# Retention front by token halves, and experts 3 to 9 with their gelu written back to PSUM

## The chip, the cores and the metric

One core of a Trainium2 chip runs the whole program as one launch. The metric is device microseconds of that core. TensorE is called PE, VectorE DVE, ScalarE ACT, GpSimd POOL, and SyncE (which issues most transfers) SP.

## The reference, cut to what matters

Two transformer layers on T = 32 x 17 = 544 tokens of width 128. Layer 0: patch embedding, layer norm, retention over 8 heads of 16, layer norm, a mixture of 2 shared and 8 routed gelu experts. Layer 1: talking-heads attention and a 32-expert mixture; the change leaves it alone. The parts that the change touches:

```python
q, k, v = (einsum('bhsd,hde->bhse', x, w) for w in (wq, wk, wv))   # complex weights
scores = einsum('bhse,bhte->bhst', q, k) * decay_mask
y = einsum('bhst,bhte->bhse', scores, v).real
yn = (y - mean(y)) * rsqrt(var(y) + 1e-5) * gn_scale + gn_bias     # per head of 16
g = (x @ w1).real
h = x + ((g * sigmoid(g)) * yn) @ w2                                # real part
xt = layernorm(h)
probs = softmax(xt @ gate_w.T + gate_b); weights of the best 2 of 8
ffn = sum over experts: weight[e] * (gelu(xt @ w1[e].T + b1[e]) @ w2[e].T + b2[e])
```

## The kernel before, in words

The 544 tokens are worked in G = 5 groups (four of 119 = 7 images of 17, one of 68) wherever tokens lie on partitions, and in two halves of 272 columns wherever they lie on columns. Each engine runs its own hand-written list in order, and semaphores join them; an instruction that waits holds all behind it on its engine.

*Retention.* PE projects keys and queries in six 128-row blocks (`w_proj`, both halves each, two bank pairs in turn); ACT takes blocks 0, 2, 4 and DVE blocks 1, 3, 5 out of PSUM (L554 to L558, L786 to L790). Then, per group: `scores`, the product with the decay mask on DVE (`decayed`, L801), `values_gates` (values and gate input, copied by ACT at L565 with a Tanh at L566), `retain`, `centre` (subtracts the head mean by a matmul), ACT's squares (L582), DVE's sum of them (`head_var`, L811), POOL's power of -0.5 (`head_rstd`, L473), three products and sums on DVE (`gate_heads`, `scale_heads`, `offset_heads`), a turn and `retention_out` on PE, the residual and layer norm (`retained`, `stats`, `aggregate`, `variance`), again a power on POOL (`rstd`, L425), `normalise`, a turn on PE, ACT's copy to `xT`, and DVE's split of it in a rounded part and the rest (`token_hi` L840, `token_lo` L845). POOL also computes the gates (`gates`, four products or sums a group, L459 to L465) and splits expert weights in the same way (`split_w1` L438 and L441, `split_w2` L448 and L451); its list is written out by hand. `fill` issues matmuls on a constant whose results nobody reads.

*Experts.* Every fp32 product is made of three matmuls of rounded parts: hi x hi, lo x hi, hi x lo. Per expert, `up` computes four chunks of 128 hidden rows (six matmuls of 272 columns each) into two bank pairs in turn; ACT writes the gelu to `hid` (L613) and, two chunks at once, the rounded `hid_hi` (L619); DVE writes `hid_lo` (`low`, L891); `down` multiplies back (24 matmuls), and DVE weighs the result (`scaled`, L907) and adds it to `acc` (L911) half by half (`combine0`). Experts 0 to 2 and their weights' spreading are written out; experts 4 to 9 run in a hardware loop of two experts, in which half an `up` alternates with half a `down` of the expert before.

SP loads the weights of expert e + 2 into the slot of e when that is split. The order of all this is program order alone; no planner is in it.

## Time and profile before

| | |
|---|---|
| median of 3 runs | 274.51 us (272.94 to 275.83) |
| profiled execution | 271.62 us, of which the span of the instructions is 269.8 |
| PE busy | 232.5 us (86%) |
| DVE busy | 170.4 us (63%) |
| ACT busy | 98.0 us (36%) |
| POOL busy | 108.3 us (40%) |
| chain that ended last | PE 60%, DVE 14%, POOL 7%, "issue" 7%, ACT 6% |

The busy shares are means over the span. The chain that ended last follows, back from the last instruction, what each step waited for; the timelines give each instruction with its start and what it was idle for.

### The profile page before, as it was taken

Reading aid. Unit: us, or ns where it says so; the run is one execution under the profiler, and the core shown is the slowest. Engines: PE = TensorE matmul, PEld = TensorE weight load, DVE = VectorE, ACT = ScalarE, POOL = GpSimd, SP = SyncE. Lnnn points to the kernel's source line nnn. Section 1 sums busy time; section 2 is a strip of 40 time slices with the busy share of each in tenths; the row PEclk is TensorE's granted clock in tenths of the full one; section 3 lists DMA queues with packets and bytes.
Section 4 is the critical chain, followed back from the end, with each engine's and each line's share of the span. In section 5 each row is a group of like instructions: output and inputs, shape, how many; then the busy total and the mean of one; then the engine's idle time right before and its main releaser. Section 6 shows DMA issues by size and latency. Waiting matters only on the chain.

```text
span 269.8 us, 4667 instructions
## 1 busy us (share of the span) xinstructions
PE 232.5 (86%) x1709; PEld 184.1 (68%) x1709; DVE 170.4 (63%) x417; ACT 98.0 (36%) x198; POOL 108.3 (40%) x116
## 2 busy tenths in 40 slices
PE   7899995444799999998878989899888799999993
PEld 4756574334688898988876556799763577777772
DVE  0152776667656688899997307766726948565852
ACT  1013331111876378777730470033432122303300
POOL 6066749945299688999941200000016000000000
PEclk9979998555899999999997999999999779999998
DMA  7995200200001222221000960000000000000001
GB/s 241 242 276 129 77 4 4 77 0 10 29 8 42 71 80 78 79 78 39 0 2 0 338 284 2 0 2 0 4 0 2 0 0 0 4 0 0 2 1 41
...
## 3 DMA queue, kind: packets, MB, share of 16 engines
...
q8 instruction: 12, 0.20, 0.3%
q14 instruction: 7, 0.06, 0.1%
...
## 4 chain that ended last, share of the span: by engine, by line
PE 60%; DVE 14%; POOL 7%; issue 7%; ACT 6%; DMA 3%; SPq 1%; DVEq 1%; ACTq 0%
PE ps L1167 57%; DVE hid_lo L891 4%; POOL gn_rstd L473 3%; DMA patchesT<-in_patchesT 3%; ACT hid L613 2%; DVE scaled L907 1%; PE ps L1177 1%; ACT hid_hi L619 1%; POOL ln_rstd L425 1%; DVE xn L726 1%; PE ps L1480 1%; ACT attnT L654 1%; SPq L345 1%; DVE xT_hi L840 1%; DVE bn L713 0%
## 5 line engine op out<-in xcount | busy, mean ns | idle before, releaser
L425 POOL TENSOR_TENSOR ln_rstd<-ln_var,minus_half 119x1 f32<-119x1 f32 x20 | 10.8, 546 | 75.5 <-DVE ln_var L721 75.4
L891 DVE TENSOR_TENSOR hid_lo<-hid,hid_hi 128x1088 fp32r<-128x1088 f32 x18 | 33.0, 1853 | 5.1 <-ACT hid_hi L619 5.1
L613 ACT ACTIVATE hid<-ps,b_cols 128x544 f32<-128x544 f32 x40 | 27.6, 714 | 18.4 <-PE ps L1167 17.3
L1167 PE MATMUL ps<-hid_hi,w_hi 128*128 128x272 f32 x80 | 24.7, 308 | 4.2 <-DVE hid_lo L891 4.1
L1105 DVE TENSOR_SCALAR back<-ps,slot_col 88x272 fp32r<-88x272 f32 x32 | 15.7, 496 | 13.9 <-PE ps L1167 13.8
L1167 PE MATMUL ps<-hid_hi,w_lo 128*128 128x272 f32 x80 | 23.8, 297 | 0.0
L1167 PE MATMUL ps<-hid_lo,w_hi 128*128 128x272 f32 x80 | 23.7, 297 | 0.0
L619 ACT CAST hid_hi<-hid 128x1088 fp32r<-128x1088 f32 x20 | 22.1, 1105 | 1.1
L1167 PE MATMUL ps<-filler 128*128 128x512 bf16 x66 | 19.0, 423 | 1.5 <-DVE filler L769 1.5
L545 ACT COPY xT<-ps 128x119 f32<-128x119 f32 (+1 forms) x20 | 5.0, 251 | 41.9 <-PE ps L1177 41.9
L1167 PEld LDWEIGHTS ps<-hid_hi,w_hi 128*128 128x128 f32 x80 | 15.6, 195 | 6.1 <-DVE hid_lo L891 3.9
L1167 PE MATMUL ps<-xT_hi,w_hi 128*128 128x272 f32 x80 | 17.9, 306 | 2.2 <-ACT hid L613 1.4
L441 POOL TENSOR_TENSOR w_lo<-w_slot,w_hi 128x512 fp32r<-128x512 f32 x10 | 18.4, 1841 | 0.8
L1167 PE MATMUL ps<-xT_hi,w_lo 128*128 128x272 f32 x80 | 17.0, 295 | 0.0
L1167 PE MATMUL ps<-xT_lo,w_hi 128*128 128x272 f32 x80 | 17.0, 294 | 0.0
L438 POOL TENSOR_TENSOR w_hi<-w_slot,one 128x512 fp32r<-128x512 f32 x10 | 15.3, 1527 | 2.1 <-PE ps L1167 2.1
L1167 PEld LDWEIGHTS ps<-hid_lo,w_hi 128*128 128x128 f32 x80 | 15.7, 197 | 0.0
L1167 PEld LDWEIGHTS ps<-hid_hi,w_lo 128*128 128x128 f32 x80 | 15.7, 196 | 0.0
L1167 PEld LDWEIGHTS ps<-xT_hi,w_hi 128*128 128x128 f32 x80 | 12.8, 195 | 3.7 <-issue 1.5
L448 POOL TENSOR_TENSOR w_hi<-w_slot,one 128x512 fp32r<-128x512 f32 x10 | 13.7, 1369 | 2.6 <-PE ps L1167 2.6
L451 POOL TENSOR_TENSOR w_lo<-w_slot,w_hi 128x512 fp32r<-128x512 f32 x10 | 14.2, 1422 | 0.8
L911 DVE TENSOR_TENSOR acc<-acc,scaled 128x272 f32<-128x272 f32 x16 | 14.1, 881 | 0.6
...
## 6 DMA issues: line engine op xcount, KB each, us to landing
...
```

Source lines behind the costliest of these rows:

```text
L425: nc.gpsimd.tensor_tensor(ln_rstd[:, g:g + 1], ln_var[:, g:g + 1], minus_half[:], ALU.pow).then_inc(rstd_ready, 1)
L438: nc.gpsimd.tensor_tensor(w1_hi[slot][:], w1_slot[slot][:], one[:].to_broadcast([128, FF]), ALU.mult).then_inc(w1_hi_ready, 1)
L441: nc.gpsimd.tensor_tensor(w1_lo[slot][:], w1_slot[slot][:], w1_hi[slot][:].bitcast(F32), ALU.subtract).then_inc(w1_split, 1)
L448: nc.gpsimd.tensor_tensor(w2_hi[slot][:], w2_slot[slot][:], one[:].unsqueeze(2).to_broadcast([128, FC, D]), ALU.mult).then_inc(w2_hi_ready, 1)
L451: nc.gpsimd.tensor_tensor(w2_lo[slot][:], w2_slot[slot][:], w2_hi[slot][:].bitcast(F32), ALU.subtract).then_inc(w2_split, 1)
L473: nc.gpsimd.tensor_tensor(gn_rstd[0:n, own], gn_var[0:n, own], minus_half[0:n].to_broadcast([n, H]), ALU.pow).then_inc(grstd_ready, 1)
L613: nc.scalar.activation(halves(hid[:, parity, c]), ps[:, 2 * (c % 2):2 * (c % 2) + 2, 0:HALF], ACT.Gelu, bias=b1_cols[:, bass.ds(e * FC + c ...
L619: nc.scalar.copy(hid_hi[:, parity, c - 1:c + 1, :], hid[:, parity, c - 1:c + 1, :]).then_inc(hid_hi_ready, 1)
L891: nc.vector.tensor_tensor(hid_lo[:, parity, 2 * p:2 * p + 2, :], hid[:, parity, 2 * p:2 * p + 2, :], hid_hi[:, parity, 2 * p:2 * p + 2, :] ...
L911: nc.vector.tensor_tensor(acc[:, half], acc[:, half], scaled[:, half], ALU.add).then_inc(down_used, 1)
L1105: nc.vector.tensor_scalar(halves(back[:, (u // 2) % 8, :])[:, u % 2], ps[0:PAIR, 4 + u % 2, 0:HALF], slot_col[:, 0:1], None, ALU.is_equal) ...
L1167: return nc.tensor.matmul(out_, lhsT, rhs, start=first, stop=last)
```

## The change

*Front.* PE projects the first token half of all six blocks as soon as three groups of tokens are there, each block to its own bank, and the second halves later, between scores; ACT and DVE share the first halves, ACT takes all second halves. The centring matrix gets a second copy, scaled by `gn_scale` on POOL, so that `centre` gives both the plain centred values (for the squares) and the scaled ones, and `gates` needs two products instead of four; ACT makes 0.5 + 0.5 tanh (`sigmoids`). On POOL the splits of expert 1 move behind all powers and that of expert 0's second matrix ahead of them, and three of the head powers move. ACT writes `xT_hi` straight from PSUM (`tokens_out`); `token_hi` is gone. PE's list is written out by groups, with fillers in its second part.

*Tables.* ACT starts with a Gelu on one element. The router's exp(x) becomes (1 + t) / (1 - t) with t = tanh(x / 2): a Tanh on ACT and three more steps on DVE. A one-element Exp follows the last expert.

*Experts 3 to 9.* Chunks use three bank pairs in turn. ACT writes the gelu back into the chunk's own PSUM banks and the rounded copy from there, chunk by chunk; DVE subtracts out of PSUM (`chunk_low`). The loops are unrolled.

```diff
+    return 2 * (((e - PEELED) * FC + c) % 3)
...
+                pool.wait_ge(sigmoid_ready, g + 1)
+                nc.gpsimd.tensor_tensor(gate[0:n, g, :], gate_t[0:n, g, :], vg[0:n, g, 2 * D:3 * D],
+                                        ALU.mult).then_inc(gate_ready, 1)
+                pool.wait_ge(gate_ready, g + 1)
                 nc.gpsimd.tensor_tensor(gate_o[0:n, g, :], gate[0:n, g, :], gn_bias[0:n, :],
                                         ALU.mult).then_inc(gates_ready, 1)
...
+            here(pool, "gn_scale", "centre_w")
+            nc.gpsimd.tensor_tensor(centre_w[:, :, 1, :], centre_w[:, :, 1, :],
+                                    gn_scale[:].rearrange("p (j c) -> p j c", j=2), ALU.mult).then_inc(centre_ready, 1)
             split_w1(0, 0, 16, False)
+            split_w2(0, 0, 16, None)
...
+            here(pool, "gn_bias")
             gates(0)
             gates(1)
             gates(2)
             head_rstd(0)
+            head_rstd(1)
             gates(3)
+            head_rstd(2)
             gates(4)
-            head_rstd(1)
-            split_w2(0, 0, 16, None)
-            head_rstd(2)
+            rstd(1, range(0, 1))
+            head_rstd(3)
+            rstd(1, range(1, 2))
+            head_rstd(4)
+            rstd(1, range(2, G))
             split_w1(1, 1, 16, False)
-            head_rstd(3)
-            rstd(1, range(0, 1))
-            head_rstd(4)
-            rstd(1, range(1, G))
             split_w2(1, 1, 16, None)
...
                     act.wait_ge(xn_turned, layer * G + g + 1)
                     nc.scalar.copy(xT[:, cols(g)], ps[:, TURN_BANK[layer] + g % 2, 0:rows(g)]).then_inc(xT_ready, 1)
...
+            def project_out(u, a):
+                kind, j = u // 2, u % 2
+                own = slice(a * HALF, (a + 1) * HALF)
+                if a == 0:
+                    act.wait_ge(proj_done, u + 1)
+                    src = ps[:, u % 4, 0:HALF]
                 else:
-                    last = nc.scalar.mul(halves(qT0[:, 0, 1, :]), src, -1.0)
+                    act.wait_ge(proj_done, 7 + u)
+                    src = ps[:, 5 + u % 3, 0:HALF]
+                if kind == 0:
+                    last = nc.scalar.copy(kT[:, j, own], src)
+                elif kind == 1:
+                    last = nc.scalar.activation(qT0[:, j, 0, own], src, ACT.Copy, scale=sign[:, 0:1])
+                else:
+                    last = nc.scalar.mul(qT0[:, j, 1, own], src, -1.0)
                 last.then_inc(proj_out, 1)
...
+            def sigmoids(g):
+                n = rows(g)
+                act.wait_ge(tanh_ready, g + 1)
+                nc.scalar.activation(gate_t[0:n, g, :], gate_t[0:n, g, :], ACT.Identity, bias=half_one[0:n, 0:1],
+                                     scale=0.5).then_inc(sigmoid_ready, 1)
...
+            def tokens_out(g):
+                act.wait_ge(xn_turned, G + g + 1)
+                nc.scalar.copy(xT_hi[:, cols(g)], ps[:, TURN_BANK[1] + g % 2, 0:rows(g)]).then_inc(xT_hi_ready, 1)
+                nc.scalar.copy(xT[:, cols(g)], ps[:, TURN_BANK[1] + g % 2, 0:rows(g)]).then_inc(xT_ready, 1)
...
             values_out0(1)
+            squares(0)
+            heads_out(1)
+            sigmoids(1)
             values_out0(2)
-            for i in range(1, G + 6):
-                if i <= 2:
-                    values_out0(i + 2)
-                if i - 1 < G:
-                    heads_out(i - 1)
-                if 0 <= i - 4 < G:
-                    z_out(i - 4)
-                if 0 <= i - 2 < G:
-                    squares(i - 2)
-                if 0 <= i - 6 < G:
-                    turn_out(1, range(i - 6, i - 5))
+            squares(1)
+            heads_out(2)
+            sigmoids(2)
+            values_out0(3)
+            squares(2)
+            heads_out(3)
+            sigmoids(3)
+            values_out0(4)
+            z_out(0)
+            squares(3)
+            heads_out(4)
+            sigmoids(4)
+            z_out(1)
+            squares(4)
+            tokens_out(0)
+            z_out(2)
+            tokens_out(1)
+            z_out(3)
+            tokens_out(2)
+            z_out(4)
+            tokens_out(3)
+            tokens_out(4)
             act.wait_ge(shifted, 1)
-            nc.scalar.activation(probs[:, :, 0:ER], probs[:, :, 0:ER], ACT.Exp).then_inc(exp_ready, 1)
+            nc.scalar.activation(probs[:, :, 0:ER], probs[:, :, 0:ER], ACT.Tanh, scale=0.5).then_inc(exp_ready, 1)
...
-                gelus(k * 2 + 4, 0, (hid_lo_ready, k * 4 + 3), k * 4 + 8)
-                gelus(k * 2 + 5, 1, (hid_lo_ready, k * 4 + 5), k * 4 + 10)
+            for e in range(PEELED, EA):
+                for p in range(2):
+                    for c in (2 * p, 2 * p + 1):
+                        act.wait_ge(up_done, e * FC + c + 1)
+                        chunk = ps[:, up_bank(e, c):up_bank(e, c) + 2, 0:HALF]
+                        nc.scalar.activation(chunk, chunk, ACT.Gelu,
+                                             bias=b1_cols[:, e * FC + c:e * FC + c + 1]).then_inc(hid_ready, 1)
+                    for c in (2 * p, 2 * p + 1):
+                        act.wait_ge(hid_ready, e * FC + c + 1)
+                        nc.scalar.copy(halves(hid_hi[:, e % 2, c, :]),
+                                       ps[:, up_bank(e, c):up_bank(e, c) + 2, 0:HALF]).then_inc(hid_hi_ready, 1)
...
+                if nth == 1:
+                    step(nc.vector.tensor_scalar(odds[:], p, -1.0, 1.0, ALU.mult, ALU.add))
+                    step(nc.vector.reciprocal(odds[:], odds[:]))
+                    step(nc.vector.scalar_tensor_tensor(p, p, 1.0, odds[:], ALU.add, ALU.mult))
...
-                    variance(1, i - 4)
+            for g in range(G - 1):
+                decayed(g)
+            head_var(0)
+            gate_heads(0)
+            decayed(G - 1)
+            for t in range(G + 4):
+                if t + 1 < G:
+                    head_var(t + 1)
+                if t < G:
+                    scale_heads(t)
+                if t + 1 < G:
+                    gate_heads(t + 1)
+                if t < G:
+                    offset_heads(t)
+                if 0 <= t - 2 < G:
+                    normalise(1, t - 2)
+                if 0 <= t - 1 < G:
+                    retained(t - 1)
+                    stats(1, t - 1)
+                    aggregate(1, t - 1)
+                    variance(1, t - 1)
+                if 0 <= t - 4 < G:
+                    token_lo(t - 4)
             n = rows(G - 1)
...
+            def chunk_low(e, c):
+                dve.wait_ge(hid_hi_ready, hi_count(e, c))
+                nc.vector.tensor_tensor(halves(hid_lo[:, e % 2, c, :]), ps[:, up_bank(e, c):up_bank(e, c) + 2, 0:HALF],
+                                        halves(hid_hi[:, e % 2, c, :].bitcast(F32)),
+                                        ALU.subtract).then_inc(hid_lo_ready, 1)
+            def combine0(e, a):
+                half = slice(a * HALF, (a + 1) * HALF)
+                dve.wait_ge(down_done, 2 * e + 3 + a)
+                if e > NS:
+                    dve.wait_ge(down_used, 2 * (e - NS) + a + 1)
+                nc.vector.tensor_tensor(scaled[:, half], ps[:, 6 + a, 0:HALF], w_all[:, e - NS, half],
+                                        ALU.mult).then_inc(scaled_ready, 1)
+                dve.wait_ge(scaled_ready, 2 * (e - NS) + a + 1)
+                nc.vector.tensor_tensor(acc[:, half], acc[:, half], scaled[:, half],
+                                        ALU.add).then_inc(down_used, 1)
             for g in range(G):
...
-                    dve.wait_ge(down_used, k * 4 + (2 * s + 4))
-                    combine0(k * 2 + (3 + s), 1 - s)
-            dve.wait_ge(down_used, 2 * (EA - 2))
-            combine0(EA - 1, 1)
+            for e in range(PEELED + 1, EA + 1):
+                if e == PEELED + 1:
+                    combine0(2, 0)
+                    combine0(2, 1)
+                for p in range(2):
+                    if e < EA:
+                        chunk_low(e, 2 * p)
+                        chunk_low(e, 2 * p + 1)
+                    combine0(e - 1, p)
...
+            def project_in(u, a):
+                if a == 0:
+                    if u >= 4:
+                        pe.wait_ge(q_out if u % 2 else proj_out, u // 2 - 1)
+                    bank = u % 4
+                else:
+                    if u >= 3:
+                        pe.wait_ge(proj_out, u + 1)
+                    bank = 5 + u % 3
+                mm(ps[:, bank, 0:HALF], w_proj[:, u, :], xT[:, a * HALF:(a + 1) * HALF]).then_inc(proj_done, 1)
...
+            def tokens_in(g):
+                turn_tokens(1, range(g, g + 1))
             pe.wait_ge(proj_out, 3)
             pe.wait_ge(q_out, 3)
             scores(0)
+            pe.wait_ge(xT_ready, G)
+            for u in range(3):
+                project_in(u, 1)
+            scores(1)
+            for u in range(3, 6):
+                project_in(u, 1)
+            pe.wait_ge(proj_out, 9)
+            scores(2)
+            retain(0)
             values_gates(1)
+            scores(3)
+            centre(0)
+            retain(1)
             values_gates(2)
-            for i in range(1, G + 7):
-                if i < G:
-                    scores(i)
-                if i <= 2:
-                    values_gates(i + 2)
-                if i - 1 < G:
-                    retain(i - 1)
-                if 0 <= i - 4 < G:
-                    turn_z(i - 4)
-                if 0 <= i - 2 < G:
-                    centre(i - 2)
-                if 0 <= i - 4 < G:
-                    retention_out(i - 4)
-                if i == 6:
-                    here(pe, "gate_w")
-                    pe.wait_ge(s_out, 4 * G)
-                if 0 <= i - 6 < G:
-                    turn_tokens(1, range(i - 6, i - 5))
-                if 0 <= i - 7 < G:
-                    logits(1, i - 7, 4, gate_w)
+            scores(4)
+            centre(1)
+            retain(2)
+            values_gates(3)
+            centre(2)
+            retain(3)
+            values_gates(4)
+            turn_z(0)
+            centre(3)
+            retention_out(0)
+            retain(4)
+            turn_z(1)
+            centre(4)
+            retention_out(1)
+            here(pe, "gate_w")
+            pe.wait_ge(s_out, 4 * G)
+            tokens_in(0)
+            turn_z(2)
+            fill(2, 3)
+            retention_out(2)
+            tokens_in(1)
+            turn_z(3)
+            fill(2, 3)
+            logits(1, 0, 4, gate_w)
+            retention_out(3)
+            tokens_in(2)
+            turn_z(4)
+            fill(2, 3)
+            logits(1, 1, 4, gate_w)
+            retention_out(4)
+            tokens_in(3)
+            fill(4, 3)
+            logits(1, 2, 4, gate_w)
+            logits(1, 3, 4, gate_w)
+            tokens_in(4)
+            fill(2, 3)
+            logits(1, 4, 4, gate_w)
...
+            def late_up(e, chunks):
+                slot = e % 2
+                for c in chunks:
+                    if c == 0:
+                        pe.wait_ge(w1_split, e + 1)
+                    nth = (e - PEELED) * FC + c
+                    if nth >= 3:
+                        pe.wait_ge(hid_lo_ready, lo_count(e, c) - 3)
+                    elif nth == 2:
+                        pe.wait_ge(down_used, 2)
+                    else:
+                        pe.wait_ge(hid_ready, PEELED * FC - 1 + c)
+                    for i, (w, x) in enumerate(((w1_hi, xT_hi), (w1_lo, xT_hi), (w1_hi, xT_lo))):
+                        for a in range(2):
+                            last = mm(ps[:, up_bank(e, c) + a, 0:HALF], w[slot][:, c * 128:(c + 1) * 128],
+                                      x[:, a * HALF:(a + 1) * HALF], i == 0, i == 2)
+                    last.then_inc(up_done, 1)
+            def late_down(e, a):
+                slot = e % 2
+                if a == 0:
+                    pe.wait_ge(w2_split, e + 1)
+                pe.wait_ge(scaled_ready, 2 * (e - PEELED) + a + 1)
+                for c in range(FC):
+                    if a == 0:
+                        pe.wait_ge(hid_lo_ready, lo_count(e, c))
+                    for i, (w, x) in enumerate(((w2_hi, hid_hi), (w2_lo, hid_hi), (w2_hi, hid_lo))):
+                        last = mm(ps[:, 6 + a, 0:HALF], w[slot][:, c, :], x[:, slot, c, a * HALF:(a + 1) * HALF],
+                                  c == 0 and i == 0, c == FC - 1 and i == 2)
+                last.then_inc(down_done, 1)
+            late_up(3, range(FC))
             pe.wait_ge(w_all_out, ER)
             down(2, 0, 6)
-            with pe.Fori(0, (EA - 4) // 2) as k:
-                for s in range(2):
-                    for part in range(2):
-                        up(k * 2 + (4 + s), s, chunks=range(2 * part, 2 * part + 2))
-                        down(k * 2 + (3 + s), 1 - s, 4 + 2 * s, k * 4 + (1 + 2 * s),
-                             token_halves=range(part, part + 1))
-            down(EA - 1, 1, 4, 2 * EA - 7)
```

Left out of the diff: the tile and semaphore declarations (`half_one`, `table`, `odds`), the PSUM bank numbers (`VG_BANKS` is now 4, 5, 6, 7, 7), the layout of `centre_w` ([128, 2, 2, 64] instead of [128, 64]), and access patterns that follow from these.

## Rows read from the trace of the kernel before

**Rows 1.** Windows: stretch, length, busy us (instructions) per engine, PE's granted clock, DMA.
```profile
44.00:56.00 12.00, 4.27 (x32) 2.98 (x20) 8.01 (x21) 1.60 (x6) 10.03 (x9) 0.56 0.16 45
56.00:66.60 10.60, 4.55 (x21) 3.78 (x20) 7.19 (x28) 1.47 (x6) 5.64 (x7) 0.50 0.00 0
...
72.00:91.60 19.60, 18.91 (x123) 15.80 (x121) 12.69 (x18) 12.19 (x16) 17.06 (x10) 1.00 0.14 41
...
119.00:140.00 21.00, 17.52 (x134) 16.67 (x133) 20.79 (x19) 14.10 (x17) 18.43 (x11) 1.00 0.07 23
```

**Rows 2.** Chain of waits in order of time, retention: start, length, what.
```profile
38.03 1.68 POOL gn_rstd L473
39.71 0.45 POOL gate L459
...
45.23 1.02 POOL w_hi L448
```

**Rows 3.** Timeline, front: start, length, engine, operation, count, idle before.
```profile
20.51 6.23 PE L1167 MATMUL ps<-xT,w_proj 128*128 128x272 f32 x24 [0.40 <-ACT xT L545]
...
21.77 0.61 ACT L554 COPY kT<-ps 128x544 f32<-128x544 f32 x1 [1.40 <-PE ps L1167]
...
26.59 0.81 PE L1167 MATMUL ps<-w_vg,xT 128*119 128x384 f32 x2
...
27.66 1.10 PE L1167 MATMUL ps<-qT,kT 32*119 32x238 f32 x16 [0.26 <-DVE qT L790]
...
28.72 2.33 DVE L801 TENSOR_TENSOR sd<-ps,decay 119x476 f32<-119x476 f32 x4 [1.21 <-PE ps L1167]
...
43.12 0.48 PE L1167 MATMUL ps<-w_ret_out,zT 128*119 128x128 f32 x2
```

**Rows 4.** Timeline, end of the front and first expert.
```profile
58.42 0.75 PE L1167 MATMUL ps<-w_ret_out,zT 128*119 128x128 f32 x2 [2.25 <-DVE h L836]
...
63.09 0.54 POOL L425 TENSOR_TENSOR ln_rstd<-ln_var,minus_half 119x1 f32<-119x1 f32 x1 [1.46 <-DVE ln_var L721]
...
64.94 0.91 PE L1167 MATMUL ps<-gate_w,xT 128*119 128x8 f32 x4
...
66.58 0.82 PE L1167 MATMUL ps<-xT_hi,w_hi 128*128 128x272 f32 x2 [0.74 <-DVE xT_hi L840]
...
68.39 1.28 ACT L613 ACT_TABLE_LOAD   x1 [0.69 <-PE ps L1167]
...
70.96 0.20 DVE L885 TENSOR_TENSOR w_rows<-weight,w_rows 119x40 fp32r<-119x40 f32 x1
...
72.06 0.57 PE L1177 MATMUL ps<-ident,w_rows 119*18 119x119 f32 x4
```

**Rows 5.** Timeline of DVE, late experts.
```profile
109.62 1.28 DVE L891 TENSOR_TENSOR hid_lo<-hid,hid_hi 128x1088 fp32r<-128x1088 f32 x1
...
122.51 4.43 DVE L891 TENSOR_TENSOR hid_lo<-hid,hid_hi 128x1088 fp32r<-128x1088 f32 x2
...
129.50 4.43 DVE L891 TENSOR_TENSOR hid_lo<-hid,hid_hi 128x1088 fp32r<-128x1088 f32 x2
```

**Rows 6.** Instructions of tile scaled: count, ns min/median/max, first and last start.
```profile
L907 DVE TENSOR_TENSOR scaled<-ps,w_all x16: 424/428/441, 99.7 to 144.6; 128x272 f32<-128x272 f32 x16
L911 DVE TENSOR_TENSOR acc<-acc,scaled x16: 441/815/1883, 100.2 to 145.1; 128x272 f32<-128x272 f32 x16
```

**Rows 7.** Timeline of PE, first-layer matmuls of expert 4.
```profile
98.06 0.41 PE L1167 MATMUL ps<-xT_hi,w_hi 128*128 128x272 f32 x2
98.31 0.42 PE L1167 MATMUL ps<-xT_hi,w_lo 128*128 128x272 f32 x2
```

**Rows 8.** Timeline of ACT, expert loop.
```profile
121.96 1.40 ACT L613 ACTIVATE hid<-ps,b_cols 128x544 f32<-128x544 f32 x2 [1.25 <-PE ps L1167]
123.38 1.11 ACT L619 CAST hid_hi<-hid 128x1088 fp32r<-128x1088 f32 x1
```

**Rows 9.** Timeline of ACT, start of layer 1.
```profile
160.15 1.28 ACT L648 ACT_TABLE_LOAD   x1
```

172 lines of the change are left out of this document (71 added, 101 removed).

## The prediction

> **What bounds the kernel now.** I read the table of windows first, since the mean over the span hides the stages [rows 1]. Two stretches that the change touches leave TensorE waiting. From 44.0 to 66.6 us PE is busy 8.8 of 22.6 us at a granted clock of 0.56 and then 0.50 (the 1.2 GHz level); from 119 to 140 it is busy 17.5 of 21 us while VectorE (DVE) is busy 20.8. Between them, from 72.0 to 91.6, PE is busy 18.9 of 19.6 and nothing can be gained without removing matmuls.
>
> The chain of waits says what sets the first stretch [rows 2]: GpSimd (POOL). It runs five head powers of 1.64 to 1.69 us (`gn_rstd`), and between them, on its in-order queue, the gates of groups 3 and 4 (4.0 us, 39.7 to 43.6) and two weight splits, 45.2 to 47.5 and 49.2 to 51.5. The five layer-norm powers follow at 2.0 us a group, the last at 63.09 [rows 4].
>
> The timelines of DVE and ACT say what sets the second. An expert costs DVE two `hid_lo` of 2.2 us (4.43 together), two `scaled` of 0.43 and two `acc` (median 0.815, up to 1.06 in the loop, 0.44 at least), and the pattern repeats after 7.0 us [rows 5, 6]. PE needs 24 + 24 matmuls at 0.125 us for it (two start every 0.25 us [rows 7]), 6.0 us. ACT needs 2 x 1.40 + 2 x 1.11 = 5.0 [rows 8]. So DVE is late by 1.0 us per expert.
>
> **Part 1, the retention front.** Before, the six projections of both halves ran 20.51 to 26.8, the first scores began at 27.66, and the first decay product 1.06 later [rows 3]. A 272-column call costs about 0.46 (21.77 less 20.51, less 0.3 from a call's end to its reader, is two calls). After, the first half needs only three groups' tokens: six calls (2.8), a token turn (0.2) and `values_gates(0)` (0.75, near the 0.81 row) from 20.06, where the fillers behind the fourth token turn end, give 23.85 for scores(0). DVE's evacuation of the sixth call ends there too. That is 3.8 us earlier.
>
> Then I walk the queues with the row durations. scores(1) 26.3. ACT now does all six second-half evacuations, the last ends at 30.0 and holds scores(2) there; scores(3) 32.9, scores(4) 36.7. The decay products (2.33 each) run about 4 us earlier. But the new order hands it back: POOL does `head_rstd(0)` after `gates(2)`, which waits for `sigmoids(2)`, and ACT has that behind `values_out0(2)`, `squares(1)` and `heads_out(2)`. That one waits for `retain(2)` on PE, done at 39.75. So sigmoids(2) ends at 40.5, gates(2) (two products of 0.46 with their waits, 1.0) at 41.5, and the first head power runs 41.5 to 43.2, where before it began at 38.03 [rows 2]. Behind it on DVE wait `gate_heads(1)`, and behind that `centre(2)` on PE (43.9). The same loop makes gates(3) wait until 46.7 and gates(4) until 50.3.
>
> From the start of the first head power to the end of the last layer-norm power POOL took 63.63 - 38.03 = 25.6 us: ten powers 11.1, gates 4.0, splits 4.7, waiting 5.8. After, gates cost 2.0, the splits are gone (one is done before 25 us, two after the last power, before up(1) and before expert 0's `hid_lo` need POOL), and by the walk waiting grows to about 7.3: 20.4. So the last power ends near 61.9, 1.7 earlier. Behind it the token tail was 63.63 to 66.58: a `normalise` and a `token_hi` that sat beside POOL's split, then `token_lo`. Now `tokens_out` writes both copies on ACT (2 x 0.22 to 0.26) and no split runs beside.
>
> What I can't read is PE's clock there. A 128-column pair costs 0.48 at the high level and 0.75 at the low one [rows 3, 4]. With the low clock the 12 fillers of the tail (0.43 each) and the logits stand ahead of the last token turn, and up(0) starts at 64.8. With the high clock they cost half, `retention_out` releases each layer norm sooner, and it is 61.2. The fillers keep PE busy where it was idle, so I take the middle, 62.9, and keep both ends: 1.8 to 5.4 us earlier than 66.58, 3.7 taken.
>
> **Router and the first table.** Before, DVE had the weights 5.2 us after the logits (65.85 to 71.16, its 40-element steps 0.2 each), and PE turned them when up(0) was over, at 72.06 [rows 4]. Exp becomes Tanh and three DVE steps, +0.6. ACT's table load of 1.28 at 68.39 held up(0)'s third chunk 0.83 and goes; that gain is covered by the router chain, 62.9 + 0.2 + 4.5 + 0.6 = 68.2 for the turn. So the gain at this point stays 3.7. Experts 0 to 2 then run as before (19.6 us, PE full).
>
> **Part 2, experts 3 to 9.** Per half expert (two chunks) the new prices are:
> - PE: 12 first-layer and 12 second-layer matmuls, 3.0 us.
> - ACT: two gelus PSUM to PSUM and two 544-column copies PSUM to SBUF. No row has an activation that writes PSUM. The SBUF form of 0.70 is nearest; a copy of 544 columns took 0.61 [rows 3]. 2.6 us.
> - DVE: `chunk_low` of 544 columns with one operand in PSUM. The decay product, 476 columns with one operand in PSUM, is 2.33/4 = 0.58, so about 0.66. `scaled`, also with a PSUM operand, stays 0.43 in all 16 cases while POOL works; only the SBUF pairs stretch (`hid_lo` 1.28 to 2.2, `acc` 0.44 to 1.06) [rows 5, 6]. 2 x 0.66 + 0.43 + 0.81 to 1.06 = 2.6 to 2.8.
> - POOL: four splits took 6.9 per expert beside `hid_lo`; alone a split, two products, is 2.35 (two of them are the 4.7 above), so 4.7: no bound.
>
> PE is the longest, but three PSUM pairs make a loop: chunk n+3 waits for `chunk_low` n. From one second chunk to the next: matmuls 0.75, to ACT 0.2, gelu 0.72, copy 0.62, `chunk_low` 0.66, hand-overs 0.15: 3.1 us. I take a period P of 3.1 for a half expert, where it was 3.5. The whole stretch: up(3) and its first wait for `chunk_low` 4.6, down(2) 3.0, 12 periods, down(9) 3.3, last combine 1.1: 12.0 + 12P = 49.2 us. Before, 91.6 to 145.6 is 54.0, the same sum with 3.5. Gain 4.8; with P = 3.0 it is 6.0. The low end: if an activation within one PSUM pair pays reading and writing in turn (0.45 more for 544 columns), ACT needs 3.5 and the gain is about zero.
>
> The Trainium skill ("ScalarE: Activation LUTs", the section on the pipeline) says that ScalarE writes PSUM faster than SBUF. No run here shows that yet; by it the gelu would cost less than the SBUF row and the sum would lean to P = 3.0.
>
> The dummy Exp moves a table load that was already in ACT's idle time (160.15 [rows 9]): nothing. `centre_w` grows by 96 KB, loaded before 20 us: nothing; its scaling on POOL (0.5) lies before the splits.
>
> **The sum.** 269.8 - 3.7 - 4.8 = 261.3 us of span. The profiled execution took 271.62 and the median is 274.51, 2.9 above it. I carry the difference to the median: 274.5 - 8.5 = 266.0.
>
> **Rivals.**
> - A, as summed, own range 263 to 268.5: chance 0.50.
> - B, the front gives nothing much (low clock throughout, gates further behind the sigmoids than I walk): 0 to 1.8 less 4.8, about 269. For it, PE idle from 40.5 to 43.9 in my walk, and a fall to the low level followed such an idle time before. 0.17.
> - C, the front keeps the high clock and P is 3.0: -5.4 - 6.0, 263, with the fillers letting more go 261. 0.15.
> - D, ACT becomes the bound through reading and writing one PSUM pair, P = 3.5: -3.7, 270.8. 0.10.
> - E, Tanh and Gelu are not in one table: the dummy Gelu buys nothing, the front pays a load of 1.28 before the first Tanh (some 0.8 of it covered by ACT's wait for the second halves), and Gelu is loaded again at expert 0. About 0.5 + 0.8 back: 267.5. 0.05. 
> - F, slower: the gelu in place costs far more. ACT holds P at 2g + 1.24, and all gains are gone when 12.0 + 12P exceeds 54.0 + 3.7, so P = 3.81 and g = 1.3 us against the 0.70 of the SBUF form. At double plus the turn, g = 1.6, P = 4.4 and the time is 274.5 - 3.7 + 11 = 282. Nothing in the rows speaks for it. 0.03.
>
> A measurement of this kernel tells about 1% (2.7 us) from no change. Faster takes A, C, E, most of B and D: 0.91. Same gets the rest of B and D, 0.06. Slower is F, 0.03. The range leaves out C's tail, D's upper part and F: 260.5 to 271.
>
> **What would show it.** First scores near 23.9; first head power near 41.5 and the last layer-norm power near 61.9 (B: after 63; C: before 60.5); the granted clock between 44 and 63; up(0) near 62.9. Two table loads (E: four). `chunk_low` near 0.66 whatever POOL does; gelu near 0.70 (D: 1.15, F: above 1.3). In experts 4 to 9 `scaled` pairs every 6.2 us, with PE idle about 0.1 per half expert. The part after the experts keeps its 124.2 us (269.8 - 145.6). I am wrong if `chunk_low` stretches like `hid_lo`, if the gelu in PSUM is dearer, or if the front's order stalls longer than walked.

## The result, and the profile after

The kernel with the change takes 277.15 us (median of 20 runs, 273.02 to 287.04), the kernel before 274.12 (20 runs, 270.89 to 278.86): ratio 1.0101, 95% interval 1.0065 to 1.0137. It is 1.0% slower, where 3% faster was forecast. Some executions of a kernel run at a lower granted clock and some per cent longer (the profiled ones of `hold`, `early`, `both`, `both_fill` and `after_fill` below are such); ratios compare only the others, medians and ranges take all. The changed kernel's profiled execution has a span of 273.0 us (269.8 before).

The starts of a few PE instructions cut both spans into stages (us; "turn" is the transposition of the router's weights, "turn of acc" the last wait of PE for the finished sum of the experts):

| | first token turn | scores(0) | up(0) | turn | up(1) | up(3) | turn of acc | span |
|---|---|---|---|---|---|---|---|---|
| before | 17.25 | 27.66 | 66.58 | 72.06 | 73.54 | 91.63 | 145.60 | 269.8 |
| after | 17.35 | 23.71 | 65.79 | 78.15 | 79.77 | 99.42 | 148.76 | 273.0 |
| predicted | | 23.85 | 62.9 | 68.2 | | | | 261.3 |

The experts' stretch, up(3) to the turn of acc, shrank from 53.97 to 49.34 us, as forecast (49.2). But 6.9 us were lost between up(0) and the turn. The windows of the changed kernel (columns as in [rows 1]; the third is the lost stretch):

```profile
44.00:56.00 12.00, 7.92 (x85) 5.74 (x85) 4.16 (x17) 3.00 (x11) 7.75 (x10) 0.72 0.01 3
56.00:66.60 10.60, 8.17 (x40) 5.00 (x40) 8.58 (x31) 2.46 (x13) 7.67 (x9) 0.84 0.00 0
66.60:78.15 11.55, 4.28 (x20) 3.75 (x21) 10.68 (x33) 5.07 (x7) 7.92 (x6) 0.78 0.17 45
...
119.00:140.00 21.00, 21.00 (x164) 20.71 (x164) 16.28 (x28) 16.31 (x28) 15.38 (x14) 1.00 0.19 55
```

From 66.6 to 78.15 PE is busy 4.3 of 11.6 us and DVE 10.7. From 119 to 140 PE has no gap and DVE is busy 16.3 us, where they had 17.5 and 20.8 [rows 1]. The busiest groups of that last window:

```profile
L686 ACT ACTIVATE ps<-ps,b_cols 128x544 f32<-128x544 f32 x14 | 9.6, 688 | 4.7 <-PE ps L1238 4.3
L970 DVE TENSOR_TENSOR hid_lo<-ps,hid_hi 128x544 fp32r<-128x544 f32 x14 | 9.5, 719 | 5.0 <-ACT hid_hi L690 5.0
L690 ACT CAST hid_hi<-ps 128x544 fp32r<-128x544 f32 x14 | 7.9, 621 | 0.0
```

PE's two largest waits between 23 and 79 us (engine and line, whom it waited for, total us, times, longest):

```profile
PE ps L1248 <- DVE w_rows L951: 5.5, 1, 5.5
PE ps L1238 <- DVE z L885: 4.2, 2, 3.4
```

The first is the router's last step. In DVE's timeline of the router some steps of at most 119 x 40 elements last 0.9 to 2.4 us:

```profile
63.84 1.05 DVE L789 TENSOR_SCALAR xn<-h,mv,ln_rstd 119x128 f32<-119x128 f32 x1 [0.47 <-POOL ln_rstd L442]
64.81 2.52 DVE L912 TENSOR_TENSOR xT_lo<-xT,xT_hi 128x119 fp32r<-128x119 f32 x3
67.26 0.18 DVE L943 TENSOR_TENSOR probs<-ps,gate_b 119x32 f32<-119x32 f32 x1
67.36 0.15 DVE L946 TENSOR_TENSOR probs<-ps,gate_b 68x8 f32<-68x8 f32 x1
...
67.77 0.89 DVE L806 TENSOR_TENSOR probs<-probs,r_max 119x40 f32<-119x40 f32 x1
...
71.85 2.03 DVE L823 CAST top_f<-top_i 119x40 f32<-119x40 uint32 x1
...
74.73 2.35 DVE L950 CAST w_rows<-weight 119x40 fp32r<-119x40 f32 x1
77.12 0.98 DVE L951 TENSOR_TENSOR w_rows<-weight,w_rows 119x40 fp32r<-119x40 f32 x1
```

The same steps took about 0.2 us in the kernel before, and POOL was idle for 6.19 us beside them:

```profile
69.71 0.18 DVE L755 CAST top_f<-top_i 119x40 f32<-119x40 uint32 x1
...
70.74 0.18 DVE L884 CAST w_rows<-weight 119x40 fp32r<-119x40 f32 x1
...
72.22 5.00 POOL L506 TENSOR_TENSOR hid_lo<-hid,hid_hi 128x1088 fp32r<-128x1088 f32 x2 [6.19 <-ACT hid_hi L619]
```

POOL's timeline in the changed kernel:

```profile
63.76 1.05 POOL L455 TENSOR_TENSOR w_hi<-w_slot,one 128x512 fp32r<-128x512 f32 x1
...
66.17 1.08 POOL L465 TENSOR_TENSOR w_hi<-w_slot,one 128x512 fp32r<-128x512 f32 x1
67.33 1.28 POOL L468 TENSOR_TENSOR w_lo<-w_slot,w_hi 128x512 fp32r<-128x512 f32 x1
71.35 2.49 POOL L517 TENSOR_TENSOR hid_lo<-hid,hid_hi 128x1088 fp32r<-128x1088 f32 x1 [2.74 <-ACT hid_hi L674]
74.57 2.47 POOL L517 TENSOR_TENSOR hid_lo<-hid,hid_hi 128x1088 fp32r<-128x1088 f32 x1 [0.73 <-ACT hid_hi L674]
77.00 1.04 POOL L455 TENSOR_TENSOR w_hi<-w_slot,one 128x512 fp32r<-128x512 f32 x1
```

Lay one over the other: each of the single slow steps ends 0.04 to 0.08 us after the POOL instruction that was running when it began (64.89 and 64.81, 68.66 and 68.61, 73.88 and 73.84, 77.08 and 77.04, 78.10 and 78.04). `probs` from PSUM (67.36) lies inside a POOL product as well and takes 0.15, as in the kernel before. My theory after this reading: a short DVE step with its operands in SBUF waits for the end of the long POOL product beside it, and the change brought such products under the router. The rival: the router is later for a reason of its own (the Tanh steps, the clock).

### The profile page after: what moved, and what is told of

Same layout as the page of the kernel before. It is cut to its first block, busy times and chain, and to the rows that moved or that the text cites. A ratio compares the mean times of both kernels' runs of the same rounds, so it can differ in the third digit from the quotient of the medians.

```text
span 273.0 us, 4563 instructions
## 1 busy us (share of the span) xinstructions
PE 239.1 (88%) x1721; PEld 187.9 (69%) x1721; DVE 161.4 (59%) x429; ACT 99.7 (37%) x229; POOL 92.1 (34%) x106
## 4 chain that ended last, share of the span: by engine, by line
PE 74%; DVE 11%; ACT 4%; POOL 4%; DMA 3%; issue 2%; SPq 1%; DVEq 0%; ACTq 0%
PE ps L1238 71%; DMA patchesT<-in_patchesT 3%; POOL gn_rstd L486 2%; PE ps L1248 1%; PE ps L1625 1%; ACT attnT L717 1%; POOL ln_rstd L442 1%; DVE w_rows L950 1%; DVE top_f L823 1%; DVE xT_lo L912 1%; SPq L361 1%; DVE xn L789 1%; DVE top_i L821 1%; DVE probs L806 0%; DVE dots_m L1044 0%
## 5 line engine op out<-in xcount | busy, mean ns | idle before, releaser
L970 DVE TENSOR_TENSOR hid_lo<-ps,hid_hi 128x544 fp32r<-128x544 f32 x28 | 19.0, 719 | 12.6 <-ACT hid_hi L690 12.6
L686 ACT ACTIVATE ps<-ps,b_cols 128x544 f32<-128x544 f32 x28 | 19.3, 689 | 14.9 <-PE ps L1238 14.0
L1238 PE MATMUL ps<-filler 128*128 128x512 bf16 x78 | 23.4, 430 | 1.5 <-DVE filler L837 1.5
L1238 PE MATMUL ps<-xT_hi,w_hi 128*128 128x272 f32 x80 | 19.3, 325 | 2.8 <-DVE hid_lo L970 1.3
L1238 PE MATMUL ps<-xT_hi,w_lo 128*128 128x272 f32 x80 | 17.5, 302 | 0.0
L455 POOL TENSOR_TENSOR w_hi<-w_slot,one 128x512 fp32r<-128x512 f32 x10 | 11.1, 1106 | 15.5 <-PE ps L1238 15.5
L869 DVE TENSOR_TENSOR sd<-ps,decay 119x476 f32<-119x476 f32 (+1 forms) x20 | 10.8, 603 | 8.9 <-PE ps L1238 8.9
L690 ACT CAST hid_hi<-ps 128x544 fp32r<-128x544 f32 x28 | 15.8, 620 | 0.0
L458 POOL TENSOR_TENSOR w_lo<-w_slot,w_hi 128x512 fp32r<-128x512 f32 x10 | 15.0, 1497 | 0.8
L1238 PEld LDWEIGHTS ps<-xT_lo,w_hi 128*128 128x128 f32 x80 | 13.5, 203 | 1.1 <-DVE xT_lo L912 1.1
L1238 PEld LDWEIGHTS ps<-filler 128*128 128x128 bf16 x78 | 8.4, 112 | 7.9 <-issue 2.4
## 6 DMA issues: line engine op xcount, KB each, us to landing
m<-in_m SPq DMA_DIRECT2D x2, 2048.0 KB, 10.7
```

The costliest lines, as they stand in the source:

```text
L455: nc.gpsimd.tensor_tensor(w1_hi[slot][:], w1_slot[slot][:], one[:].to_broadcast([128, FF]), ALU.mult).then_inc(w1_hi_ready, 1)
L458: nc.gpsimd.tensor_tensor(w1_lo[slot][:], w1_slot[slot][:], w1_hi[slot][:].bitcast(F32), ALU.subtract).then_inc(w1_split, 1)
L686: nc.scalar.activation(chunk, chunk, ACT.Gelu, bias=b1_cols[:, e * FC + c:e * FC + c + 1]).then_inc(hid_ready, 1)
L690: nc.scalar.copy(halves(hid_hi[:, e % 2, c, :]), ps[:, up_bank(e, c):up_bank(e, c) + 2, 0:HALF]).then_inc(hid_hi_ready, 1)
L869: nc.vector.tensor_tensor(sd[0:n, g % 2, r, :, :, 0:n], src, decay[0:n, r, :, 0:n].unsqueeze(2).to_broadcast([n, 2, 2, n]), ALU.mult).then ...
L970: nc.vector.tensor_tensor(halves(hid_lo[:, e % 2, c, :]), ps[:, up_bank(e, c):up_bank(e, c) + 2, 0:HALF], halves(hid_hi[:, e % 2, c, :].bi ...
```

## The experiments

The ratios are to the kernel before on the same chip, with 95% intervals. Stage lengths (us) come from the one profiled execution of each kernel. `after_fill`, `after_power` and the other names are explained below.

| kernel | ratio | scores(0) to up(0) | up(0) to turn | up(1) to up(3) | up(3) to turn of acc |
|---|---|---|---|---|---|
| before | 1 | 38.92 | 5.48 | 18.09 | 53.97 |
| after | 1.0101 | 42.08 | 12.36 | 19.65 | 49.34 |
| experts_only | 0.9975 (0.993 to 1.0019) | 38.92 | 6.75 | 18.08 | 49.36 |
| experts_again | 1.0009 (0.9902 to 1.0115) | 38.92 | 5.48 | 18.09 | 49.35 |
| front_only | 1.0424 (1.0361 to 1.0487) | 42.93 | 12.35 | 19.65 | 52.50 |
| hold | 0.9798 (0.974 to 0.9857) | 41.65 | 7.18 | 19.52 | 49.36 |
| early | 1.0135 (1.0075 to 1.0195) | 41.64 | 11.75 | 24.59 | 49.36 |
| both | 0.9897 (0.9837 to 0.9958) | 41.36 | 5.70 | 23.92 | 49.35 |
| before_busy | none, one execution | 39.56 | 12.99 | 24.57 | 52.50 |
| hold_power | 0.9828 (0.9771 to 0.9885) | 38.82 | 7.19 | 18.08 | 49.35 |
| both_fill | 0.9815 (0.975 to 0.988) | 42.15 | 5.73 | 18.09 | 49.36 |
| after_power | 1.0013 (0.9956 to 1.007) | 37.95 | 13.59 | 19.72 | 49.32 |
| after_fill | 1.0198 (1.0099 to 1.0296) | 41.27 | 13.60 | 19.72 | 49.37 |
| all_four | 0.9659 (0.9576 to 0.9742) | 38.58 | 6.78 | 18.08 | 49.35 |

**The two halves of the change.** `experts_only` is the kernel before with the new experts 3 to 9; `front_only` is the change with the old ones.

> The kernel before with only the part on experts 3 to 9 (gelu back into PSUM, three bank pairs, unrolled lists). Theory and rivals agree here: this part is sound. From up(3) to the first turn of acc 49.3 us where it was 54.0, a half expert every 3.10 us, and the router stretch as in the kernel before (turn of the weights near 72.1). Span about 265.1, time about 4.7 us (1.7%) below the kernel before. If the part costs elsewhere (the last combine, layer 1), the gain is smaller.

> Everything of the change but experts 3 to 9, which stay as in the kernel before (hid by gelu on ACT to SBUF, two halves of hid_lo a time). Theory (the front and the router carry the whole loss, the experts the whole gain, and they add up): up(0) to the turn of the weights 12.4 us, up(3) to the last turn of acc 54.2 instead of 49.3, span 278 us (273.0 + 4.9), ratio to the kernel before 1.027. Rival (the late experts' gain is had only because they begin later): up(3) to the last turn below 52.

`experts_only`: the stretch is 49.36 us, the Exp and Gelu sets are loaded as before, yet the median is 271.97 us against 272.91, 0.3% where 1.7% was expected. In the profiled execution the first scores began at 30.10 us (27.66 before), and up(0) to the turn took 6.75 at the low clock; these two take back 3.7 of the 4.6 gained.

`front_only`: median 282.9 against 272.6, slower by 4.2% where 2.7% was expected; up(0) to the turn 12.35. The loss is in the front and the router; 3.6 us of this execution's span are a low clock at the kernel's end (see `experts_again`). The rival, a stretch of experts below 52, did not come, but neither did 54.2: it is 52.50. The windows say why. First the kernel before, then `front_only`:

```profile
134.00:140.00 6.00, 4.54 (x34) 4.35 (x35) 5.93 (x6) 3.06 (x4) 4.17 (x3) 1.00 0.00 0
140.00:146.00 6.00, 5.12 (x27) 4.71 (x26) 4.32 (x12) 0.00 (x0) 0.00 (x0) 0.72 0.01 3
```

```profile
140.00:146.00 6.00, 5.28 (x41) 4.83 (x39) 5.93 (x6) 4.48 (x6) 5.92 (x4) 1.00 0.00 0
146.00:152.00 6.00, 3.99 (x26) 3.38 (x26) 5.83 (x11) 1.95 (x3) 0.15 (x1) 1.00 0.00 0
```

In the kernel before, the last six microseconds of the stretch ran at a granted clock of 0.72, in `front_only` at 1.00, though PE was idle for 1.46 and 1.47 us at the same place of the two. `before_busy` (below), with the old experts too, kept the clock and also took 52.50. So about 1.5 of the 53.97 us were the clock, and the new experts' own pace is worth 3.1 us.

**POOL kept away from the router** (`hold`):

```diff
+            pool.wait_ge(weight_ready, 1)
             for p in range(2):
                 pool.wait_ge(hid_hi_ready, p + 1)
...
```

> The changed kernel, with one more wait: GpSimd starts expert 0's hid_lo only when VectorE has written the router's weights. Theory (GpSimd's 2.5 us instructions hold VectorE's router steps): the steps at the top_f cast and at the two w_rows, 2.03 + 2.35 + 0.98 us, fall to about 0.2 each, the turn of the weights comes at 73.3 instead of 78.15, hid_lo then ends near 78.4, before down(0) needs it, and the span is 268.2 instead of 273.0. The splits before remain in the way. Rival 1 (the front's own order, gates behind sigmoids and so late powers, is what costs): nothing changes, 273.0. Rival 2 (TensorE's low clock costs): nothing changes but by the shorter idle time.

One wait takes 5.2 us off the stretch to the turn (7.19 also in `hold_power`, below), and the kernel becomes 2.0% faster than before (1.4 to 2.6%). The turn came at 75.53 and not at 73.3, because the first scores of this execution began at 26.70 and not at 23.71; counted from there it is 0.8 us earlier than expected. DVE's timeline in `hold`, then POOL's:

```profile
74.02 0.19 DVE L824 CAST top_f<-top_i 119x40 f32<-119x40 uint32 x1
...
75.06 0.18 DVE L951 CAST w_rows<-weight 119x40 fp32r<-119x40 f32 x1
75.28 0.20 DVE L952 TENSOR_TENSOR w_rows<-weight,w_rows 119x40 fp32r<-119x40 f32 x1
```

```profile
75.55 4.95 POOL L518 TENSOR_TENSOR hid_lo<-hid,hid_hi 128x1088 fp32r<-128x1088 f32 x2 [4.77 <-DVE w_rows L952]
```

The same instructions in the same order, 0.19, 0.18 and 0.20 in place of 2.03, 2.35 and 0.98. The Tanh steps and the front's order are still there, so the router's lateness has neither as its main cause (the Tanh steps are a small part, below), and both recorded rivals, that nothing would change, fall.

**The other direction** (`before_busy`): the kernel before, with POOL given work under its router.

```diff
             rstd(1, range(1, G))
+            pool.wait_ge(w2_loaded[1], 16)
+            for i in range(7):
+                nc.gpsimd.tensor_tensor(w2_hi[1][:], w2_slot[1][:],
+                                        one[:].unsqueeze(2).to_broadcast([128, FC, D]), ALU.mult).then_inc(busy, 1)
+                pool.wait_ge(busy, i + 1)
             split_w2(1, 1, 16, None)
```

> The kernel before, with seven more products of 128x512 on POOL (w_hi of expert 1 written again, 1.04 us each; nothing computed changes) ahead of split_w2(1), so that POOL is busy from 63.6 to about 72.2 us, under xn, xT_lo and the router on DVE. Theory A (DVE instructions with two SBUF operands and its copies wait while POOL runs, for up to a whole POOL instruction each): xT_hi's casts, the subtraction in probs, top_f and the two w_rows steps last 0.6 to 1.3 us each in place of about 0.2; the turn of the weights starts at 74 to 77 us instead of 72.06, span up by 2 to 5 us. Theory B (the router of the changed kernel was late for a reason of its own, such as the Tanh steps): every step keeps its 0.2 us, the turn stays at 72.1.

One execution took 285.25 us against a median of 272.6, and the turn came at 80.38, later than expected (74 to 77). DVE's timeline:

```profile
68.53 0.20 DVE L748 TENSOR_REDUCE r_max<-probs 119x5 f32<-119x40 f32 x1
68.76 0.65 DVE L749 TENSOR_TENSOR probs<-probs,r_max 119x40 f32<-119x40 f32 x1
...
69.94 0.19 DVE L753 RECIPROCAL r_sum<-r_sum 119x5 f32<-119x5 f32 x1
...
74.22 2.41 DVE L767 TENSOR_TENSOR picked<-picked,second 119x40 bf16<-119x40 bf16 x1
...
76.89 2.42 DVE L890 CAST w_rows<-weight 119x40 fp32r<-119x40 f32 x1
```

POOL's, where the seven dummies end at 71.59:

```profile
63.77 7.82 POOL L501 TENSOR_TENSOR w_hi<-w_slot,one 128x512 fp32r<-128x512 f32 x7
...
74.08 2.48 POOL L512 TENSOR_TENSOR hid_lo<-hid,hid_hi 128x1088 fp32r<-128x1088 f32 x1
76.80 2.47 POOL L512 TENSOR_TENSOR hid_lo<-hid,hid_hi 128x1088 fp32r<-128x1088 f32 x1 [0.23 <-ACT hid_hi L625]
```

The dummies and the split behind them cost 0.2 to 1.1 us a step and pushed the router back until it met `hid_lo`, which cost 2.2 a step. A reduction and a reciprocal beside the dummies were not held. The collision alone makes the old router slow, with Exp and the old front.

**Not every POOL instruction holds DVE.** POOL's powers (`gn_rstd`, 119 x 8, 1.6 us) do not. In the changed kernel, POOL's line and then DVE's:

```profile
43.97 3.29 POOL L486 TENSOR_TENSOR gn_rstd<-gn_var,minus_half 119x8 f32<-119x8 f32 x2
```

```profile
45.74 0.29 DVE L894 TENSOR_TENSOR z<-z,gn_rstd 119x128 f32<-119x128 f32 x1 [1.83 <-POOL gn_rstd L486]
```

This product of two SBUF operands began inside the second power, which had 1.5 us left, and took its usual 0.29. The fourteen traces have 47 steps of `z` and `xn` that began in such a power with over 0.5 us left, and none took more than 0.35. Beside a split, `z` took 1.06 in the kernel before (at 45.33). Which property of the POOL instruction decides, its operation or its size, no run separates.

**Splits out of the tail** (`early`, and `both` = `hold` and `early`): `split_w1(1)` and `split_w2(1)` stand right after `gates(0)`.

> The changed kernel with both splits of expert 1 moved into GpSimd's idle time behind gates(0), near 27 us. Theory: between 63.8 and 68.6 nothing of GpSimd stands in VectorE's way any more, so the last normalise falls from 1.05 to 0.35, three token_lo from 2.52 to 0.8 and the first router subtraction from 0.89 to 0.2: the router starts 2.4 us earlier, the hid_lo collision stays, turn of the weights near 75.8, span about 270.7. Rival 1: gates(1) isn't delayed (it waits until 38.3 anyhow), so 273.0. A cost if the products at 27 to 32 hold VectorE's decay products: these read PSUM and one SBUF tile, so none expected.

> The wait of hold and the move of early together. Theory: turn of the weights near 71.0, since both collisions are gone; from there as in the changed kernel, with less idle time of TensorE before experts 0 to 2: span about 265.5, some 4 us below the kernel before. Rival 1: 273.0. If it is 3 us or more above 265.5, something besides GpSimd's instructions is late in the router stretch.

In `both`, `xn` of the last group takes 0.35 instead of 1.05, and up(0) to the turn is 5.70 against 7.18 in `hold`. That gain was more than lost: up(1) to up(3) took 23.92 us. `early` shows the same loss (24.59) and only 0.6 us of gain, since `hid_lo` still meets the router. Windows of `both`:

```profile
69.00:72.00 3.00, 1.01 (x10) 0.73 (x8) 2.40 (x23) 2.91 (x4) 0.33 (x1) 1.00 0.01 3
73.00:79.00 6.00, 5.86 (x26) 5.38 (x26) 0.72 (x1) 3.24 (x4) 5.89 (x4) 0.58 0.01 3
79.00:88.00 9.00, 9.00 (x35) 7.51 (x34) 5.19 (x5) 1.81 (x2) 3.32 (x3) 0.52 0.11 29
```

PE is busy without a gap from 79 to 88 and issues 35 matmuls; the granted clock is 0.52, the 1.2 GHz level. It fell at 73.9; PE had stood idle for 1.99 us before the turn at 71.65.

**Fillers in that idle time** (`both_fill`, and `after_fill` with 12 on the changed kernel):

```diff
+            fill(10, 7)
             turn(weight_ready, [1] * G, w_rows.bitcast(F32), ...
```

> The kernel with both moves (expert 0's hid_lo behind the router, expert 1's splits after gates(0)) and ten filler matmuls of 128x512 in bank 7 ahead of the turn of the router's weights, where PE stood idle for 1.99 us. Theory A (the low clock of 74 to 88 us, which made up(1) to up(3) last 23.9 instead of 18 to 19.5 us, follows from that idle time): the granted clock stays at 1.00 from the turn on, up(1) to up(3) is about 18.5 us, the span about 265.5 us. Theory B (the low clock comes from the many busy columns before it, whatever PE does in the 2 us): the clock falls to 0.50 again at 73 to 88, up(1) to up(3) stays near 24 us or becomes longer, span 270 us or above.

> The changed kernel with 12 fillers in bank 7 ahead of the turn of the weights, where PE stood idle for 5.54 us. The turn itself stays at 78.1 us, since it waits for DVE. If PE's idle time brings the low clock that follows it, the clock is high from the turn on and up(1) to up(3) takes 18.1 in place of 19.65 us: span 1.5 us less. If the low clock came from what went before, 19.6 us or more.

The same windows of `both_fill`:

```profile
69.00:72.00 3.00, 2.78 (x16) 1.27 (x16) 2.41 (x20) 2.49 (x4) 0.74 (x1) 1.00 0.01 3
73.00:79.00 6.00, 6.00 (x42) 5.24 (x41) 2.61 (x3) 4.86 (x6) 5.92 (x5) 1.00 0.01 3
79.00:88.00 9.00, 9.00 (x60) 7.65 (x60) 6.22 (x8) 4.86 (x6) 8.77 (x6) 1.00 0.27 81
```

60 matmuls in place of 35, and up(1) to up(3) in 18.09 us. Against the kernel before, the ratio is 0.9815 instead of 0.9897, with intervals that overlap. The span of this execution did not come down to the expected 265.5: it is 269.6, since the end of the kernel ran at the low clock (see `experts_again`).

In `after_fill` the expectation failed: the fillers ran at the high clock and were over in 2.5 us, PE still waited 4.73 us for `w_rows`, the clock was 0.50 afterwards and up(1) to up(3) stayed at 19.72. Nor did the turn stay where it was: it came at 81.14, with scores(0) 2.6 us later and `second` held by `hid_lo` for 2.50. Here, filling part of a wait bought nothing.

**The order of powers and gates** (`hold_power` on `hold`, `after_power` on the changed kernel):

```diff
             gates(0)
             gates(1)
-            gates(2)
             head_rstd(0)
+            gates(2)
             head_rstd(1)
```

> The changed kernel with expert 0's hid_lo products behind the router's weights, and with the power of head group 0 (gn_rstd, 1.64 us on POOL) moved ahead of gates(2). Theory A (gates(2), which waits for the sigmoid at 46.0 in the run with the wait alone, holds back a power whose variance was there at 43.0): power 0 starts at once after its variance, about 3.5 us earlier; DVE still does the last decay product first (to 46.7), so z is scaled 2 us earlier, PE's idle 46.2 to 49.4 shrinks from 3.2 to about 1.2 us, and up(0) comes 2 us earlier relative to scores(0): 39.6 instead of 41.6 us. Ratio to the run with the wait alone 0.992. Theory B (the order of the powers doesn't matter, since PE sets the pace from there): scores(0) to up(0) stays at 41.6 and the time stays within 0.5 us of the run with the wait alone.

> The changed kernel with power 0 ahead of gates(2) and nothing else: scores(0) to up(0) 38.8 us in place of 42.1 (the 2.8 us that the same edit took off beside the wait). The router's stretch keeps POOL's hid_lo products beside it, so up(0) to the turn of the weights stays at 11.5 to 12.5 us. Span about 270 us; ratio to the changed kernel 0.989. Rival (the front's gain is lost in the router's stretch, because expert 0's gelus and hid_lo come as much earlier): 13 us or more from up(0) to the turn.

scores(0) to up(0) falls from 41.65 to 38.82 us, POOL's timeline in `hold_power`:

```profile
40.95 1.67 POOL L486 TENSOR_TENSOR gn_rstd<-gn_var,minus_half 119x8 f32<-119x8 f32 x1 [0.90 <-DVE gn_var L880]
43.84 0.53 POOL L475 TENSOR_TENSOR gate<-gate_t,vg 119x128 f32<-119x128 f32 x1 [1.22 <-ACT gate_t L595]
```

Theory A holds in the trace; in the time it can't be told from `hold`, whose interval overlaps. This trace also limits what the fillers show. PE waited as long for the weights as in `both`, without fillers, and the clock stayed high:

```profile
70.53 0.94 PE L1249 MATMUL ps<-ident,w_rows 119*18 119x119 f32 x5 [1.94 <-DVE w_rows L952]
```

```profile
78.00:87.00 9.00, 9.00 (x59) 7.68 (x58) 6.39 (x7) 4.87 (x7) 8.76 (x6) 1.00 0.23 69
```

So an idle time of 2 us there does not bring the low clock every time; what else decides is open.

Without the wait the same edit shows the collision again (`after_power`), and the rival of its expectation came true: the front is 4.1 us shorter, but up(0) to the turn is 13.59, 1.2 longer than in the changed kernel. There `second` meets `hid_lo`:

```profile
70.10 2.51 DVE L827 TENSOR_TENSOR second<-iota,top_f 119x40 f32<-119x40 f32 x1
```

The ratio 1.0013 rests on four of ten executions; the median of all ten is 281.11 us (272.59 to 283.77), so no gain over the changed kernel is shown.

**All four edits** (`all_four`):

> The changed kernel with four edits together: expert 0's hid_lo behind the router's weights, expert 1's splits after gates(0), power 0 ahead of gates(2), ten fillers ahead of the turn of the weights. If the gains add up: scores(0) to up(0) 39 us (as with the power moved), up(0) to the turn 5.7 us (as with both moves on POOL), up(1) to up(3) 18.1 us, span 262 us with a high clock throughout the tail (121.5 us after the second turn), ratio to the kernel with hold and power alone 0.994. Rival: the splits after gates(0) stand in front of gates(1) and head power 0 on POOL, so that the power starts no earlier than in the run with both moves and scores(0) to up(0) is 41 us or more: span 264 us or above.

Median 263.82 us (263.18 to 270.29, 6 runs) against 274.70; by the ratio 3.4% below the kernel before (2.6 to 4.2%); span 262.2. The gains add up, except that up(0) to the turn is 6.78 and not 5.7: up(0) ran at the low clock (0.50 from 52 to 64 us).

**Where the experts' gain goes** (`experts_again`, the same kernel a second time):

> The kernel before with the change's late experts (3 to 9) alone, a second time. In its first profile the scores began at 30.10 us (27.66 before) and up(0) to the turn of the weights lasted 6.75 us at the low clock (5.48 before); its stretch of experts was 4.8 us shorter, its median only 0.25% below. Theory A (the late start is chance of that execution, from the loads): scores(0) at 27.3 to 28.0 us now, stretch 49.4 us, ratio to the kernel before 0.982 to 0.990. Theory B (the gain is given back for good, by a low granted clock over up(0) and the router in most executions): scores(0) near 28, but up(0) to the turn again 6.5 us or more, mean granted clock again 0.01 below that of the kernel before, ratio 0.994 to 1.000.

Theory A held in the trace as far as the experts, but not in the ratio (1.0009, interval 0.9902 to 1.0115); theory B had a lower mean clock right (0.907, before 0.926) and its place wrong. Up to the turn the two executions are alike (71.99 and 72.06), the stretch is 4.6 us shorter, the span is 270.3. The last 16.8 us of the kernel before, then of `experts_again`:

```profile
253.00:269.80 16.80, 10.97 (x74) 8.54 (x72) 7.87 (x21) 2.88 (x11) 0.00 (x0) 0.93 0.06 17
```

```profile
253.50:270.30 16.80, 12.01 (x49) 9.70 (x48) 3.96 (x10) 1.19 (x2) 0.00 (x0) 0.51 0.06 17
```

The end of the kernel, which the change doesn't touch, ran at a granted clock of 0.51. From the layer-norm turn after the experts to the end it took 126.81 us, against 121.62 before. `both_fill` (126.81), `front_only` (125.23), `after_fill` (125.08) and `after_power` (125.00) show it too, the other nine profiles, the changed kernel's among them (121.66), don't. What sets it off stays open: PE was busy 8.00 of 8 us in each window from 217 to 249 and 3.53 of 4 in the next, and the clock fell near 254. That this eats the experts' gain in most executions is likely from the medians, but not shown.

## Where the prediction held and where it failed

Predicted span 261.3, measured 273.0; predicted time 266.0, measured 277.15. Four terms account for the 11.7 us of span to within 0.1: up(0) 2.9, the turn 7.1, experts 0 to 2 1.7, the late experts 0.1.

- **First scores at 23.85: held** (23.71), with the half-by-half projections as walked.
- **up(0) at 62.9: 2.9 us late** (65.79). The first head power began at 43.97, not at 41.5, since retain(2) ended at 42.17 and not at 39.75. scores(3) came as walked (33.13, forecast 32.9), scores(4) at 38.23 and not 36.7: it takes the banks that the decay product of group 3 reads, that product waits for retain(1) (`sd` has two buffers), and PE has retain(1) behind scores(3) and centre(0). So a group costs about 5 us (products at 27.42, 32.42 and 37.52). That is the mis-sized term, 2.5 us. From there to the end of the last power POOL took less than forecast, 19.8 us and not 20.4, and the tail behind it 1.0 more, 2.0 us to up(0): "no split runs beside" was false, `split_w1(1)` began at 63.76, right behind that power, and held `xn` and `xT_lo`. The wait behind gates(2) was seen, and moving it back is worth 2.8 us (`hold_power`).
- **Turn 5.3 us after up(0): 7.1 us late** (12.36). This is the step that failed. "the splits are gone (one is done before 25 us, two after the last power, before up(1) and before expert 0's `hid_lo` need POOL)" asked who waits for POOL, not who works beside it. "+0.6" for the router took the steps of the trace before, in which POOL was idle from 66.0 to 72.22, throughout the router. That idle time wasn't free. Before, `hid_lo` began 2.5 us after `top_f`, now 0.5 us ahead of it: `hid_lo` came 0.9 us earlier, with up(0), and `top_f` 2.1 us later, through the tail, the held `probs` and the Tanh steps. Whether ACT's missing table load of 1.28 [rows 4] had a part in it no run tests; counted from up(0), `hid_lo` began no earlier than before (5.56 and 5.64 us). The bill from the last power to the turn, against before: four held steps 0.69 + 1.85 + 2.17 + 0.78 = 5.5, the Tanh steps with their hand-overs 0.9 (0.6 forecast), the last tokens 0.4, less the 0.9 that the turn had waited for PE: 5.9 of the 6.1 us that the turn is later. The rows had the warning: `hid_lo` 1.28 alone and 2.2 beside POOL, `acc` 0.44 and 1.06 [rows 5, 6]. I used them for the experts and not for the router.
- **Experts 0 to 2 "as before": 1.7 us late.** During PE's 5.54 us of waiting the granted clock fell to 0.50, the 1.2 GHz level, and stayed there until about 83 us.
- **Late experts 49.2: held** (49.34), gelu in PSUM 0.69 (0.70 taken), `hid_lo` 0.72 (0.66 taken), period 3.1, two table loads. Rivals D, E and F are false. But the 3.5 that it was set against fitted the old stretch by luck: PE set the pace in some of its periods (6.00 of 6 busy from 98 to 104 and 110 to 116), and 1.5 us of the 53.97 were a low clock.
- **The rest 124.2: held** in the profiled execution (124.2), not in others, see `experts_again`.

No rival was this one. Rival F, the only slower one, sat in the experts; the slower outcome came from an engine that the trace before shows idle, and 0.03 for all of "slower" was too little, even though 1.0% is at the edge of what the prediction called no change (0.06).

The Trainium skill ("SBUF — State Buffer", the section "Who interferes with whom") says that a VectorE copy, cast or tensor_scalar in its two-port mode, and any VectorE instruction with two SBUF inputs against a GpSimd instruction that reads SBUF, shut each other out for a whole instruction, while a reduction never does, nor an instruction with one operand in PSUM. The traces agree beside POOL's splits and `hid_lo`: held were `xn`, the casts `top_f` and `w_rows`, and the two-input `probs`, `second` and `picked` (up to 2.51 us for 0.20); not held were the reduction (0.20), `probs` from PSUM (0.15) and `hid_lo` from PSUM (0.72 throughout). They don't agree beside POOL's powers, which read SBUF as well and held none of 47 steps. Applied to each step of the router, beside which only splits and `hid_lo` ran, the rule gives the loss.
